# Head-by-head score products for the row maxima regrouped as four 32-row tiles, in a gated cross-attention kernel

## The edit

`qwide` and its two GpSimd products a batch are gone. A score product reads 32 rows of `qhi` (a pair of heads, with the other head of the pair masked to zero) and the same 32 rows of `khi`; four such products, of the heads 2q + a with q = 0 to 3, are issued one after another on the four 32-row groups of the array, each into a ring bank of its own, after one wait for all four banks. The heads of a half are so taken as 0 2 4 6 and 1 3 5 7, and the order of the ring and of the calls on TensorE, VectorE and ScalarE is rearranged around the four groups of a batch.

```diff
--- before.py
+++ after.py
@@ -113,7 +113,7 @@
         qT = sb1("qT", [128, 2, S]); qm = sb1("qm", [128, 2, 2, S])
         qhi = sb1("qhi", [128, 2, 2, 2, S], F32R); qlo = sb1("qlo", [128, 2, 2, 2, S], F32R)
         khi = sb1("khi", [128, 2, 2, MP], F32R); klo = sb1("klo", [128, 2, 2, MP], F32R)
-        qwide = sb1("qwide", [128, 2, 2, 8, S], F32R)
+        
 
 
         qstack = sb1("qstack", [128, 2, 2, 4, 2, S], F32R); kstack = sb1("kstack", [128, 2, 2, 4, MP], F32R)
@@ -131,7 +131,7 @@
         ln1_stat = sem("ln1_stat"); ln1_var = sem("ln1_var"); ln1_eps = sem("ln1_eps"); ln1_rstd = sem("ln1_rstd"); xl1_ready = sem("xl1_ready")
         ln2_stat = sem("ln2_stat"); ln2_var = sem("ln2_var"); ln2_eps = sem("ln2_eps"); ln2_rstd = sem("ln2_rstd"); xl2_ready = sem("xl2_ready")
         q_masked = sem("q_masked"); q_hi = sem("q_hi"); q_lo = sem("q_lo"); k_hi = sem("k_hi")
-        stack_loaded = [sem(f"stack_loaded{i}") for i in range(2)]; q_wide = sem("q_wide"); minus_ready = sem("minus_ready"); padded = sem("padded")
+        stack_loaded = [sem(f"stack_loaded{i}") for i in range(2)]; minus_ready = sem("minus_ready"); padded = sem("padded")
         wparts_ready = sem("wparts_ready"); wstage_loaded = [sem(f"wstage_loaded{i}") for i in range(2)]; halves = sem("halves")
         ctx_hi = sem("ctx_hi"); ctx_lo = sem("ctx_lo"); ctx_mix = sem("ctx_mix")
         b1_full = sem("b1_full"); b1_ready = sem("b1_ready")
@@ -164,14 +164,15 @@
         for b in range(-2, B + 1):
             attend, peak, project, prepare, finish = stages(b)
             last = b == B
-            for present, batch, names in ((peak, b + 1, "s0 s1"), (b in HOSTS[:-1], b, "prod0"), (peak, b + 1, "s2"), (project, b + 2, "xT"),
+            for present, batch, names in ((peak, b + 1, "s0 s2 s4 s6"), (b in HOSTS[:-1], b, "prod0"), (project, b + 2, "xT"),
                                           (last, B, "K0 K1"),
-                                          (peak, b + 1, "s3"), (attend, b, "m1"), (peak, b + 1, "s4"), (project, b + 2, "q"),
+                                          (attend, b, "m1"), (project, b + 2, "q"), (peak, b + 1, "s1 s3 s5 s7"),
                                           (last, B, "K2 K3"),
-                                          (peak, b + 1, "s5"), (project, b + 2, "k0"), (peak, b + 1, "s6 s7"), (project, b + 2, "k1"),
+                                          (project, b + 2, "k0 k1"),
                                           (last, B, "V0"),
-                                          (peak, b + 1, "s8 m0 s9"), (last, B, "V1 V2 prod0 prod1"), (b in HOSTS[:-1], b, "prod1"), (peak, b + 1, "s10 s11 s12"),
-                                          (project, b + 2, "v0 v1"), (peak, b + 1, "s13 s14 s15"), (project, b + 2, "v2")):
+                                          (peak, b + 1, "m0"), (last, B, "V1 V2 prod0 prod1"), (b in HOSTS[:-1], b, "prod1"),
+                                          (peak, b + 1, "s8 s10 s12 s14"), (project, b + 2, "v0 v1"),
+                                          (peak, b + 1, "s9 s11 s13 s15"), (project, b + 2, "v2")):
                 if present:
                     ring_uses += [(name, batch) for name in names.split()]
         ring_place = {use: (i % 4, i // 4) for i, use in enumerate(ring_uses)}
@@ -406,10 +407,6 @@
                     nc.gpsimd.tensor_tensor(
                         qm[:], qT[:].unsqueeze(2).broadcast_to([128, 2, 2, S]),
                         pairmask[:].unsqueeze(1).unsqueeze(3).broadcast_to([128, 2, 2, S]), ALU.mult).then_inc(q_masked, 1)
-                    for c in range(2):
-                        last = nc.gpsimd.tensor_tensor(qwide[:, b % 2, c, :, :], qT[:, c, :].unsqueeze(1).broadcast_to([128, 8, S]),
-                                                       headmask0[:].unsqueeze(2).broadcast_to([128, 8, S]), ALU.mult)
-                    last.then_inc(q_wide, 1)
                     pool.wait_ge(q_hi, b + 1)
                     nc.gpsimd.tensor_tensor(qlo[:, b % 2], qm[:], qhi[:, b % 2].bitcast(F32), ALU.subtract).then_inc(q_lo, 1)
 
@@ -521,19 +518,13 @@
                         act.wait_ge(o_full, t + 1)
                         nc.scalar.activation(oTp[:], bank(6, 4, S), ACT.Copy).then_inc(o_free, 1)
                     if attend:
-                        exponentials(b, 0, 1)
+                        exponentials(b, 0, 1, 2, 3)
                     if project:
                         drain_xT(b + 2)
                     if b == B:
                         drain_own_keys(0, 0, 1)
-                    if attend:
-                        exponentials(b, 2, 3)
                     if finish:
                         drain_tail("oT", t, oT[:, 0:2, :], bank(7, 2, S))
-                    if project:
-                        round_keys(b + 2, 0)
-                    if b == B:
-                        drain_own_keys(0, 2, 3)
                     if attend:
                         exponentials(b, 4, 5)
                     if finish:
@@ -543,11 +534,15 @@
                         for k in range(4):
                             last = nc.scalar.activation(hT[:, k, :], bank(7, 4, S)[:, k, :], ACT.Relu, bias=b1s[:, k:k + 1])
                         last.then_inc(tail_free, 1)
+                    if b == B:
+                        drain_own_keys(0, 2, 3)
+                    if project:
+                        round_queries(b + 2)
+                        round_keys(b + 2, 0)
+                    if attend:
+                        exponentials(b, 6, 7)
                     if project:
                         round_keys(b + 2, 1)
-                        round_queries(b + 2)
-                    if attend:
-                        exponentials(b, 6, 7)
                     if peak:
                         spread(b + 1, 0)
                     if attend:
@@ -608,7 +603,7 @@
                 def bias_queries(b):
 
                     bk, n = ring("q", b)
-                    need(dve, q_wide, b)
+                    need(dve, q_masked, b)
                     dve.wait_ge(ring_full[bk], n + 1)
                     nc.vector.tensor_tensor(qT[:], bank(bk, 2, S), bq0s[:].unsqueeze(2).broadcast_to([128, 2, S]),
                                             ALU.add).then_inc(ring_free[bk], 1)
@@ -672,13 +667,9 @@
                         dve.wait_ge(first_loaded, NFIRST)
                         dve.wait_ge(loaded, NLOADED)
                     if peak:
-                        maxima(b + 1, 0, 1)
+                        maxima(b + 1, 0, 2, 4, 6)
                     if project or b == B - 2:
                         split_mix(dve, b + 2, ctx_hi, ctx_mix)
-                    if b in HOSTS[:-1]:
-                        add_product(b, 0)
-                    if peak:
-                        maxima(b + 1, 2)
                     if finish:
                         dve.wait_ge(tail_full, tail("nat", t) + 1)
                         nat = bank(7, H0, 32, parts=S)
@@ -686,28 +677,21 @@
                         dve.wait_ge(rden_ready, t + 1)
                         nc.vector.tensor_tensor(o[:, 0:D].rearrange("p (h d) -> p h d", h=H0), nat[:, :, 0:D0],
                                                 rden[:].unsqueeze(2).broadcast_to([S, H0, D0]), ALU.mult).then_inc(tail_free, 1)
-                    if peak:
-                        maxima(b + 1, 3)
+                    if b in HOSTS[:-1]:
+                        add_product(b, 0)
                     if attend:
                         spread(b, 1)
-                    if peak:
-                        maxima(b + 1, 4)
                     if project:
                         bias_queries(b + 2)
                     if peak:
-                        maxima(b + 1, 5)
+                        maxima(b + 1, 1, 3, 5, 7)
+                        split(b + 1, 0)
                     if project:
                         key_remainder(b + 2, 0)
-                    if peak:
-                        maxima(b + 1, 6, 7)
-                        split(b + 1, 0)
-                        maxima(b + 1, 8)
                     if b == B:
                         drain_own_values(0, 0, 1, 2)
                     if project:
                         key_remainder(b + 2, 1)
-                    if peak:
-                        maxima(b + 1, 9)
                     if finish:
                         dve.wait_ge(tail_full, tail("y", t) + 1)
                         dve.wait_ge(biased, t + 1)
@@ -717,17 +701,17 @@
                         norm(t, 1, ln2_stat, ln2_var)
                     if b in HOSTS[:-1]:
                         add_product(b, 1)
-                    if peak:
-                        maxima(b + 1, 10)
                     if prepare and b + 3 > 0:
                         if b + 3 == 2:
                             dve.wait_ge(rest_loaded, 16)
                         norm(b + 3, 0, ln1_stat, ln1_var)
                     if peak:
-                        maxima(b + 1, 11, 12)
```

(75 more changed lines are left out.)

## The program it belongs to

```python
x = x + tanh(g_xattn[0]) * L0_xattn(layernorm(x), ctx)         # x (16, 100, 256), ctx (16, 361, 192)
# L0_xattn:
q = (x @ Wq + bq).reshape(B, N, 16, 16)
k = (y @ Wk + bk).reshape(B, M, 16, 16)
v = (y @ Wv + bv).reshape(B, M, 16, 16)
scores = einsum('bnhd,bmhd->bhnm', q, k) / sqrt(16)
attn = softmax(scores, axis=-1)                                # needs a maximum for each query and head
out = einsum('bhnm,bmhd->bnhd', attn, v).reshape(B, N, 256)
return relu(out @ W1 + b1) @ W2 + b2
# then: a product-key feed-forward with batch statistics of its queries, a second cross attention, a linear expert layer
```

## Baseline

| | before |
|---|---|
| median of 3 runs | 520.41 us (518.29 to 522.76) |
| span of the profiled execution, slowest core | 518.7 us |
| spans of the 8 cores | 514.4 to 518.7 us |
| PE busy | 455.1 us (88%) |
| PE weight loads busy | 378.6 us (73%) |
| DVE busy | 339.9 us (66%) |
| ACT busy | 246.8 us (48%) |
| POOL busy | 175.9 us (34%) |
| score products (L810), 256 | 77.7 us busy, mean 371 ns |
| row maxima (L631), 256 | 127.6 us busy, mean 526 ns |
| wide masked queries (L410), 32 | 48.1 us busy, mean 1523 ns |

### Profiler output for the unedited kernel

One profiled execution on the slowest core, in us unless ns is written; L12 is line 12 of the kernel. 1 busy time (PEld: TensorE's weight loads), 2 busy tenths in 40 slices (PEclk: granted clock), 3 DMA queues, 4 the chain that ended last, 5 costly groups with the idle time before them and its releaser, 6 DMA issues. The chain is left out here.

```text
span 518.7 us, 10927 instructions; the slowest of 8 cores (514.4 to 518.7 us)
## 1 busy us (share of the span) xinstructions
PE 455.1 (88%) x4039; PEld 378.6 (73%) x4039; DVE 339.9 (66%) x885; ACT 246.8 (48%) x668; POOL 175.9 (34%) x243
## 2 busy tenths in 40 slices
PE   0754789999999999999999999999989887967894
PEld 0643668888888888888888878888877757955672
DVE  6265467778787777877878779686752245797432
ACT  2232255755756555575555765647434231303350
POOL 8881143342533425434253342533001011610100
PEclk9976789999999999999999999999999987779997
DMA  6999835555355464735546454464532041000000
GB/s 142 244 175 213 173 98 145 146 123 158 95 133 152 117 165 94 199 75 126 156 117 187 128 137 97 115 178 136 128 96 82 1 137 47 0 1 1 0 1 16
DMA packets 47760, 58.83 MB, mean 113 GB/s; under 512 B 8844, under 2 KB 42332, under 8 KB 47708
## 3 DMA queue, kind: packets, MB, share of 16 engines
q1 hardware_dynamic: 47708, 58.14, 44.0%
HBM read 30.28 MB, written 0.20 MB: 59 GB/s over the span
## 5 line engine op out<-in xcount | busy, mean ns | idle before, releaser
L631 DVE TENSOR_REDUCE mx<-psum 100x1 f32<-100x361 f32 x256 | 127.6, 526 | 40.3 <-PE psum L810 39.6
L501 ACT ACTIVATE prob<-psum 128x400 f32<-128x400 f32 x192 | 86.2, 504 | 57.3 <-PE psum L836 56.9
L810 PE MATMUL psum<-khi,qwide 128*100 128x362 f32 x256 | 77.7, 371 | 0.8 <-ACT qstack L484 0.5
L836 PE MATMUL psum<-qstack,kstack 128*128 128x200 f32 x384 | 67.3, 298 | 7.8 <-issue 7.8
L836 PEld LDWEIGHTS psum<-qstack,kstack 128*128 128x128 f32 x384 | 50.5, 191 | 22.4 <-issue 21.0
L878 PE MATMUL psum<-e 128*128 128x256 f32 x224 | 56.3, 397 | 0.4 <-DVE klo L605 0.4
L852 PE MATMUL psum<-prob,v 128*32 128x100 f32 x1536 | 53.4, 255 | 0.4 <-ACT prob L501 0.2
L878 PEld LDWEIGHTS psum<-e 128*128 128x128 f32 x224 | 44.3, 200 | 6.9 <-DVE klo L605 0.7
L410 POOL TENSOR_TENSOR qwide<-qT,headmask 128x800 fp32r<-128x800 f32 x32 | 48.1, 1523 | 0.0
L852 PEld LDWEIGHTS psum<-prob,v 128*32 128x32 f32 x1536 | 31.6, 109 | 20.0 <-issue 14.2
L768 PE MATMUL psum<-cparts,wctx 128*128 128x362 f32 x180 | 40.2, 359 | 4.7 <-DVE qstack L646 4.7
(11 more groups left out here) (233 smaller groups left out, 761.7 us busy)
## 6 DMA issues: line engine op xcount, KB each, us to landing
kstack<-khi SPq DMA_DIRECT2D x128, 90.5 KB, 2.2
e<-in_w1T SPq DMA_DIRECT2D x16, 512.0 KB, 4.4
e<-in_w SPq DMA_DIRECT2D x16, 512.0 KB, 5.3
ctx<-in_ctxT SPq DMA_DIRECT2D x18, 361.0 KB, 3.8
qstack<-qhi SPq DMA_DIRECT2D x128, 50.0 KB, 2.1
kstack<-klo SPq DMA_DIRECT2D x64, 90.5 KB, 2.2
qstack<-qlo SPq DMA_DIRECT2D x64, 50.0 KB, 2.4
xs<-in_x SPq DMA_DIRECT2D x1, 1400.0 KB
```

What stands on the lines that cost most here:

```text
L501: nc.scalar.activation(prob[:, i % 6, :, :], bank(4 + k, 4, S), ACT.Exp, scale=D0 ** -0.5).then_inc(st_free[k], 1)
L631: nc.vector.reduce_max(mx[:, i:i + 1], bank(bk, M, parts=S), AX.X).then_inc(ring_free[bk], 1)
L810: nc.tensor.matmul(bank(bk, MP, parts=S), qwide[:, b % 2, c, hd, :], khi[:, b % 2, c, :], start=True, stop=True).then_inc(ring_full[bk], 1)
L836: last = nc.tensor.matmul(bank(4 + k, 4 * S)[:, 2 * S * a:2 * S * a + 2 * S], kstack[:, b % 2, c, q, chunk[mc]], qstack[:, b % 2, c, q, :, ...
```

## Expected

The prediction took TensorE to bound the batch loop. From 520.4 us it took off 22 us for faster score products and added 13 us of waits, giving 511 us, with a range of 497 to 524 us.

## Measured

Slower: a run takes 3.2% more time than it did.

The changed kernel is slower: 537.1 us median against 521.6 us for the kernel before in the same runs, a ratio of 1.032 (95% interval 1.027 to 1.037). 511 us with a range of 497 to 524 had been forecast. Each median is of four runs, one of which fell into a slower state of one die (553.4 and 581.1 us); the ratio leaves these out, and the medians without them are 520.4 and 536.6 us.

The account below looks back on a forecast made before the run.

Parts of the forecast that it names:

- TensorE is what bounds the batch loop: Batch loop: TensorE is the limit, busy 49.2 of 50 us at full clock, VectorE only 39.0.
- the GpSimd products that go are not waited for: Batch loop: TensorE did not wait for the removed GpSimd products, so removing them gives nothing.
- A score product costs 0.163 us: Score products on TensorE: three take 0.49 us to the next instruction's start, 0.163 us each, 0.65 us for four.
- four of them run side by side: Score products on four row groups: overlap as column groups do, so four need about one product's 0.16 us.
- A group of four costs 0.31 us, saving 22 us: Each of 64 score groups: 0.31 us including entering and leaving narrow tiles, saving 0.34 us a group, 22 us.
- The waits cost 0.8 us a batch, 13 us: TensorE waiting for ring banks that VectorE must drain: 0.8 us a batch, 13 us in 16 batches.
- the fourth group's wait: Last value product, in head 9's bank, waits for its maximum behind VectorE's remainder and normalisation: 0.3 to 1 us.
- the third group's: First value product, in head 8's bank, waits for one maximum: about 0.4 us beyond the group.
- Elsewhere there is work enough between a group and what needs its banks: Away from those two value products, 1 us or more of other TensorE work lies between group and need.
- The strongest way to end slower: TensorE drains at shape changes (group 0.5 us, saving 10), bunched maxima cost 21 us: 531 us; slower by over 1%: 0.15.

## Afterwards

### Why the prediction was wrong

The measured outcome, 537.1 us against 521.6 (ratio 1.032), comes from the new order of the work, not from the narrow products (those on 32 of the 128 rows of the array). With the new order and the old 128-row products the kernel took 538.3 us (1.031). The largest part of it is two stops of TensorE in each batch, right behind the third and the fourth group of score products, where the next instruction writes a ring bank that VectorE must first drain of a score tile just made: 1.09 us on the mean from the group's first product to the next start instead of 0.35. Shortening only the two maxima behind which TensorE stands there, from 525 to 182 ns, brought the kernel to 526.6 us; the same edit left the kernel before at 519.8 us.

Point by point, in the order of the forecast:

- TensorE is what bounds the batch loop, and the GpSimd products that go are not waited for. The first was right for the kernel before, where TensorE was busy 49.2 of 50 us. It did not stay right: after the change it is busy 45.6 of 50 us at the same granted clock (1.00). The removal of 47 us of GpSimd work gave nothing that shows: the new order took 538.3 us with that work and the wide products, 537.1 us without both.
- A score product costs 0.163 us, and four of them run side by side. Right: a lone 32-row product lets the next instruction start after 0.33 us, four on different rows after 0.35.
- A group of four costs 0.31 us, saving 22 us. This term was mis-sized. Entering and leaving the narrow shape costs 0.26 us (0.09 in, 0.17 out), where the estimate had put 0.15 us for both, so a group costs 0.44 us and the saving is 0.21 us a group, 13 us over 64 groups. With single narrow products in the old order, eleven excursions a batch at 0.22 us on the mean, the kernel took 563.5 us. The Trainium skill says in "TensorEngine Tiling (Array Packing)", section "Tiling Modes", under its key properties, that a change of the tiling mode, not just of the tile, drains the engine. The trace agrees so far as the cost comes with each change of shape and hardly with the number of tiles in between (0.33 us to the next start for one, 0.35 us for four). The Trainium skill gives in "TensorE: Matmul & The Clock Gate", under "Measured speedup vs the span model", 3.07 times for four row tiles with 512 columns. Here four heads of 362 columns went from 0.65 to 0.44 us, 1.5 times, with the way in and out of the narrow shape counted.
- The waits cost 0.8 us a batch, 13 us. This is the step that turned the sign: with these waits, even the true saving of 13 us would have left the kernel level. The places named were the right ones, and the fourth group's wait, 0.76 us, lay in its 0.3 to 1 us, but the third group's is 0.73 us and not 0.4: the estimate went by the reduction (0.47 to 0.53 us) and left out the time from the product's start to VectorE's, 0.44 us. With 0.1 us a place for TensorE to get going again (five projections in a row took 0.70 us to the next start instead of 0.59), the two places cost 1.7 us a batch, 27 us in 16.
- Elsewhere there is work enough between a group and what needs its banks. Wrong at two places. The query projection now comes 0.53 us after the two transposes ahead of it, where their next instruction came after 0.12, as ScalarE drains `xT` late; the one change of putting the transposes of x earlier took 0.39 us off a batch. And in one batch of four, where no expert product stands in between, TensorE waited 1.17 us for the normalised output, which VectorE makes only after four maxima in a row: 1.38 us between two starts instead of 0.04, 0.33 us a batch on average. Against this, the wait of 0.3 us ahead of the first key projection in the kernel before is gone.
- The strongest way to end slower was 531 us, with a saving of 10 us and waits of 21 us. That was the mechanism, and too mildly sized. Per batch in mid-loop: 0.86 us saved on the products, 0.33 us by the key wait that went, against 1.7 us at the two groups, 0.41 us at the query projection and 0.33 us at the output. That is 1.2 us more; the traces measure 1.14 us (21.71 to 22.84 us).

Saving and waits cannot simply be added, either. At the two places the projection starts when the first maximum is done: 1.12 us after the group's first product with wide products, 1.09 us with narrow ones, while the way into the narrow shape still costs 0.09 us ahead of each. So nothing is gained at these two places, half of the four that the 0.86 us a batch was counted for, and 0.13 us a batch is lost there. At the first and second group the narrow products do save 0.43 us a batch, and the traces of the two kernels show 0.24 us of it lost again at later places: 0.11 us ahead of the first key projection, 0.09 us a batch at the transposes of the output, where the wait is 1.17 us with narrow products and 0.82 us with wide ones, and 0.04 us behind the transposes that follow the first group. In all a batch takes 22.84 us with narrow and 22.91 us with wide products. Why the key projection starts later stays open.

Moving two pieces of TensorE's own work did away with the waits for the maxima and still gave 542.4 us, as a moved piece was what ScalarE, and TensorE behind it, waited for; with the transposes of x put earlier as well it was 533.5 us. How fast the narrow groups could be in an order without such stops was not tried.

### What to carry to other kernels

Before work is bunched so that it runs side by side, look at what the bunch does to the buffers: here a group fills all of a ring of four at once, and what follows at once in that ring waits for a drain that had been hidden between spread-out products. Price that wait from the product's start to the consumer's end (0.44 + 0.53 us here), not by the consumer's duration alone, and price a change of tile shape on both sides, in and out. A short pair of runs tells which drains count: shorten just the suspected ones, in the new kernel and in the old.

### What the runs showed of the hardware

- A change between 128-row and 32-row products cost TensorE 0.26 us there and back, 0.09 us before the narrow product and 0.17 us behind it, between transposed scores and the transposes of the maxima, and 0.22 us on the mean of eleven places a batch. One narrow product or four on different rows make little difference (0.33 and 0.35 us to the next start).
- Shortening a maximum straight from PSUM from 361 to 32 columns took it from 525 to 182 ns, and the wait behind it from 0.74 to 0.40 us. What a shorter maximum does not touch is 0.44 us from the product's start to that of an idle VectorE, and 0.06 us from the maximum's end to TensorE's next start.
